# Half-width normalizing, transposing and copying of the first six tiles in a pre-norm attention kernel

### What is the reference?

```python
n = (x - mean(x)) / sqrt(var(x) + 1e-5)
K, Q, V = n @ Wk, n @ Wq, n @ Wv
scores = where(causal, Q @ K.T / sqrt(1024), -inf)
x = x + softmax(scores) @ V
n2 = (x - mean(x)) / sqrt(var(x) + 1e-5)
s = max(amax(abs(n2), -1), 1e-6) / 127          # per row
acc = clip(round(n2 / s), -128, 127) @ weight_q.T
y = x + acc * s * weight_scale + bias
```

### What was edited?

In the first six tiles the normalize and the copy out are split into two instructions of 512 columns, and the transposes into two sets of four with a semaphore step each; the two halves go to the two PSUM banks, where before whole tiles took turns. The first rows are loaded ahead of the identity. The numbers of idle turns change, and the order of the early value products and of ScalarE's early list changes: the first half of the last weight pair moves behind the transposes of tile 4, and `rstd(5)` behind the copies of groups 4 to 7. Nothing changes from tile 6 on.

```diff
--- before.py
+++ after.py
@@ -220,19 +220,24 @@
             if n > 0:
                 eng.wait_ge(sem[name], n)
 
+
+        def pieces(n):
+            return n + min(n, NTA)
+
         def wait_x(eng, t):
             eng.wait_ge(sem[f"d_x{t % NX}"], 16 * (t // NX + 1))
 
         def sync_program(sy):
-            sy.dma_start(ident[:], ident_h).then_inc(sem["d_ident"], 16)
             for t in range(NT):
                 if t in (4, 5):
 
                     sy.wait_ge(sem[f"d_wv{(4, 6)[t - 4]}"], 16)
                 if t >= NX:
-                    sy.wait_ge(sem["s_xn"], t - NX + 1)
+                    sy.wait_ge(sem["s_xn"], pieces(t - NX + 1))
                 sy.dma_start(xbuf[t % NX][:], x_h[t * 128:(t + 1) * 128, :]).then_inc(
                     sem[f"d_x{t % NX}"], 16)
+                if t == 0:
+                    sy.dma_start(ident[:], ident_h).then_inc(sem["d_ident"], 16)
 
             sy.wait_ge(sem["d_wk3"], 16)
             sy.dma_start(mask[:], mask_h).then_inc(sem["d_mask"], 16)
@@ -323,9 +328,19 @@
 
         def tensor_program(te):
             def transposes(t):
-                te.wait_ge(sem["s_xn"], t + 1)
-
-                wait(te, "s_xnT0", min(t - 1, NTA))
+                if t < NTA:
+
+                    for hf in range(2):
+                        te.wait_ge(sem["s_xn"], 2 * t + hf + 1)
+
+                        wait(te, "s_xnT0", 2 * (t - 1) + hf + 1 if t > 0 else 0)
+                        for c in range(hf * KC // 2, (hf + 1) * KC // 2):
+                            ins = te.transpose(psT(hf)[:, c * 128:(c + 1) * 128],
+                                               xnbuf[t % 3][:, c * 128:(c + 1) * 128], ident[:])
+                        ins.then_inc(sem["s_trx"], 1)
+                    return
+                te.wait_ge(sem["s_xn"], pieces(t + 1))
+                te.wait_ge(sem["s_xnT0"], 2 * NTA)
                 wait(te, "s_xnT", t - 1 - NTA)
                 for c in range(KC):
                     ins = te.transpose(psT(t % 2)[:, c * 128:(c + 1) * 128],
@@ -372,7 +387,7 @@
 
                 te.wait_ge(sem[f"d_wv{sl * 4 + q}"], 16)
                 for t in tiles:
-                    te.wait_ge(sem["s_xnT0"], t + 1)
+                    te.wait_ge(sem["s_xnT0"], 2 * t + q // 2 + 1)
                     g = sl * NT0 + t
                     if q == 0:
                         bank_free(g)
@@ -384,36 +399,34 @@
                         ins.then_inc(sem["s_grp"], 1)
 
             te.wait_ge(sem["d_ident"], 16)
-            idle_turns(75)
+            idle_turns(68)
             transposes(0)
-            idle_turns(16)
+            idle_turns(8)
             first_values(0, 0, (0,))
-            idle_turns(18)
+            idle_turns(20)
             first_values(0, 1, (0,))
             transposes(1)
-            idle_turns(15)
+            idle_turns(6)
             first_values(0, 0, (1,))
             first_values(0, 1, (1,))
-            idle_turns(8)
+            idle_turns(10)
             transposes(2)
             first_values(0, 2, (0, 1))
-            first_values(0, 3, (0, 1))
-            for q in range(4):
+            for q in range(3):
                 first_values(0, q, (2,))
+            first_values(0, 3, (0, 1, 2))
             transposes(3)
             first_values(1, 0, (0, 1, 2))
-            first_values(1, 1, (0, 1, 2))
             for q in range(4):
                 first_values(0, q, (3,))
             first_values(1, 0, (3,))
-            first_values(1, 1, (3,))
+            first_values(1, 1, (0, 1, 2, 3))
             first_values(1, 2, (0, 1, 2, 3))
-            first_values(1, 3, (0, 1))
             transposes(4)
-            first_values(1, 3, (2, 3))
+            first_values(1, 3, (0, 1, 2, 3))
             for t in range(NT0, NT):
                 if t < NTA:
-                    te.wait_ge(sem["s_xnT0"], t + 1)
+                    te.wait_ge(sem["s_xnT0"], 2 * (t + 1))
                 else:
                     te.wait_ge(sem["s_xnT"], t + 1 - NTA)
                 group(2 * t)
@@ -551,12 +564,15 @@
             def normalize(t):
                 stt = st1[t % 4]
                 v.wait_ge(sem["s_rstd"], t + 1)
-                wait(v, "s_trx", t - 2)
-                v.tensor_scalar(xnbuf[t % 3][:], xbuf[t % NX][:], stt[:, 12:13], stt[:, 17:18],
-                                ALU.subtract, ALU.mult).then_inc(sem["s_xn"], 1)
+                wait(v, "s_trx", pieces(t - 2) if t > 2 else 0)
+                n = 2 if t < NTA else 1
+                for hf in range(n):
+                    cols = slice(hf * D // n, (hf + 1) * D // n)
+                    v.tensor_scalar(xnbuf[t % 3][:, cols], xbuf[t % NX][:, cols], stt[:, 12:13],
+                                    stt[:, 17:18], ALU.subtract, ALU.mult).then_inc(sem["s_xn"], 1)
 
             def copy_out(t):
-                v.wait_ge(sem["s_trx"], t + 1)
+                v.wait_ge(sem["s_trx"], pieces(t + 1))
                 v.tensor_copy(
                     xnT[:].rearrange("p (c s) -> p c s", s=S)[:, :, t * 128:(t + 1) * 128],
                     psBF[:].rearrange("p (q c u) -> p q c u", q=2, u=128)[:, t % 2]
@@ -739,24 +755,24 @@
                     s.copy(grp_dst(*groups[g]), psQ(g % NQB)).then_inc(sem["s_evV"], 1)
 
             def copy_out(t):
-                s.wait_ge(sem["s_trx"], t + 1)
-                s.copy(xnT[:].rearrange("p (c s) -> p c s", s=S)[:, :, t * 128:(t + 1) * 128],
-                       psBF[:].rearrange("p (q c u) -> p q c u", q=2, u=128)[:, t % 2]
-                       ).then_inc(sem["s_xnT0"], 1)
+                for hf in range(2):
+                    cs = slice(hf * KC // 2, (hf + 1) * KC // 2)
+                    s.wait_ge(sem["s_trx"], 2 * t + hf + 1)
+                    s.copy(xnT[:].rearrange("p (c s) -> p c s", s=S)[:, cs,
+                                                                     t * 128:(t + 1) * 128],
+                           psBF[:].rearrange("p (q c u) -> p q c u", q=2, u=128)[:, hf, cs]
+                           ).then_inc(sem["s_xnT0"], 1)
 
             for t in range(NT0):
                 rstd(t)
-                if t < NT0 - 1:
-                    copy_out(t)
-            copy_values((0, 1))
-            copy_out(NT0 - 1)
-            copy_values((2, 3))
-            rstd(NT0)
-            copy_values((4, 5))
-            copy_out(NT0)
-            rstd(NT0 + 1)
-            copy_values((6, 7))
-            copy_out(NT0 + 1)
+                copy_out(t)
+            copy_values((0, 1, 2))
+            rstd(4)
+            copy_values((3,))
+            copy_out(4)
+            copy_values((4, 5, 6, 7))
+            rstd(5)
+            copy_out(5)
 
             rstd(NT0 + 2)
             for t in range(NT0, NT):
```

### What does the profiler show before the change?

One profiled execution on the slowest core, in us unless ns is written; L12 is line 12 of the kernel. 1 busy time (PEld: TensorE's weight loads), 2 busy tenths in 40 slices (PEclk: granted clock), 3 DMA queues, 4 the chain that ended last, 5 costly groups with the idle time before them and its releaser, 6 DMA issues.

```text
span 343.8 us, 5579 instructions; the slowest of 8 cores (342.7 to 343.8 us)
## 1 busy us (share of the span) xinstructions
PE 330.5 (96%) x1780; PEld 161.7 (47%) x1780; DVE 198.8 (58%) x369; ACT 115.9 (34%) x216; POOL 84.1 (24%) x52
## 2 busy tenths in 40 slices
PE   6798999999999999999999999999999999999993
PEld 6643555554444444444454444444445444444441
DVE  1625777720544443422445378777887878778873
ACT  1345543431000000220365243443443434533850
POOL 5005100001000000000102055343455534352573
PEclk9999999999999999999999999999999999999998
DMA  6997999966100000080143157765677665697325
GB/s 153 223 180 227 246 238 232 176 172 187 59 0 3 0 0 2 0 151 38 33 86 101 31 114 166 150 157 142 134 165 186 131 182 115 144 174 156 61 111 194
DMA packets 44732, 43.16 MB, mean 126 GB/s; under 512 B 34080, under 2 KB 34080, under 8 KB 44704
## 3 DMA queue, kind: packets, MB, share of 16 engines
q1 hardware_dynamic: 40336, 34.41, 40.9%
q0 software_dynamic: 4368, 8.39, 13.7%
HBM read 31.52 MB, written 8.39 MB: 116 GB/s over the span
## 4 chain that ended last, share of the span: by engine, by line
PE 86%; DMA 8%; DVE 2%; issue 1%; POOL 1%; SPq 1%; ACT 0%; DVEq 0%; ACTq 0%; POOLq 0%
PE psF L347 25%; PE psF L457 17%; PE psF L473 15%; PE psBF L493 13%; PE psBF L440 8%; DMA wv_sb<-wv 5%; PE psF L361 3%; PE psF L493 3%; DMA xbuf<-x 2%; PE psBF L331 2%; DMA AT_sb<-A_sb 1%; POOL wv_sb L291 1%; DVE st L546 0%; DVE st L582 0%; SPq L256 0%
## 5 line engine op out<-in xcount | busy, mean ns | idle before, releaser
L306 POOL TENSOR_TENSOR x1b<-x,bb_sb 128x1024 f32<-128x1024 f32 x15 | 35.3, 2351 | 164.3 <-DVE x L617 164.3
L473 PE MATMUL psF<-Vt,AT_sb 128*128 128x512 bf16 x272 | 61.3, 379 | 0.3 <-DMA AT_sb<-A_sb 0.3
L457 PE MATMUL psF<-xnT,QT 128*128 128x512 bf16 (+3 forms) x320 | 61.4, 347 | 0.0
L794 ACT ACTIVATE A_sb<-psF,st 128x1024 bf16<-128x1024 f32 (+7 forms) x24 | 20.6, 859 | 84.4 <-DVE st L586 79.0
L493 PE MATMUL psBF<-wqt_sb,xqT 128*128 128x512 bf16 x208 | 47.3, 379 | 0.3 <-DVE xqT L714 0.3
L457 PEld LDWEIGHTS psF<-xnT,QT 128*128 128x128 bf16 x320 | 30.2, 98 | 30.5
L347 PE MATMUL psF<-wv_sb,xnT 128*128 128x512 bf16 x192 | 43.4, 379 | 0.5 <-ACT xnT L743 0.5
L473 PEld LDWEIGHTS psF<-Vt,AT_sb 128*128 128x128 bf16 x272 | 25.9, 98 | 30.0 <-issue 0.7
L313 POOL TENSOR_TENSOR outf<-t,x1b 128x1024 f32<-128x1024 f32 x13 | 30.6, 2352 | 17.6 <-DVE t L647 16.9
L617 DVE SCALAR_TENSOR_TENSOR x<-psF,st,xr 128x512 f32<-128x512 f32 x32 | 23.3, 746 | 16.5 <-PE psF L473 16.3
L582 DVE TENSOR_REDUCE st<-psF 128x1 f32<-128x1024 f32 (+7 forms) x24 | 21.5, 911 | 18.5 <-PE psF L457 12.5
(11 more groups left out here) (70 smaller groups left out, 312.0 us busy)
## 6 DMA issues: line engine op xcount, KB each, us to landing
xbuf<-x SPq DMA_DIRECT2D x16, 512.0 KB, 11.6
xr<-x SPq DMA_DIRECT2D x16, 512.0 KB, 5.5
y<-outf SPq DMA_DIRECT2D x15, 512.0 KB, 3.5
wv_sb<-wv POOLq DMA_DIRECT2D x8, 256.0 KB, 15.6
wqT_sb<-wqT POOLq DMA_DIRECT2D x4, 512.0 KB, 27.4
wkT_sb<-wkT POOLq DMA_DIRECT2D x4, 512.0 KB, 30.8
wqt_sb<-wqt POOLq DMA_DIRECT2D x1, 2048.0 KB, 9.4
wsb_sb<-wsb SPq DMA_DIRECT2D x1, 512.0 KB, 4.1
```

Source lines behind the costliest of these rows:

```text
L306: g.tensor_add(x1b_of(h)[:], x1[h % 2][:], bb[:]).then_inc(sem["s_x1b"], 1)
L457: ins = te.matmul(psS[k][:, b:b + n], QT[:, kc * S + ti * 128: kc * S + (ti + 1) * 128], xnT[:, c0:c0 + n], start=(kc == 0), stop=(kc == K ...
L473: ins = te.matmul(psMM[:, sl * 512:(sl + 1) * 512], AT_sb[h % 2][:, jj, :], Vt[:, jj * D + sl * 512: jj * D + (sl + 1) * 512], start=(jj = ...
L794: s.activation(A_sb[i % 2][:, lo * 128:hi * 128], psS[k][:, 0:(hi - lo) * 128], AF.Exp, scale=1.0 / 32.0, bias=stt[:, 2:3], accum_out=stt[ ...
```

### How long did it take before?

| what | before |
|---|---|
| time, median of 3 (lowest, highest) | 345.29 us (345.23, 345.43) |
| profiled execution: time, span of the slowest core | 345.34 us, 343.8 us |
| TensorE matmuls busy | 330.5 us (96%) |
| VectorE busy | 198.8 us (58%) |
| ScalarE busy | 115.9 us (34%) |
| granted clock, 0 to 72 us | 1.00 |
| TensorE busy in 24 to 30 us, 30 to 36 us | 5.91 us, 4.75 us of 6 |

### Did it help?

The edit cost 0.57% of the run time.

The changed kernel took 347.5 us (347.06 to 347.75, 6 runs) beside 345.36 us (345.01 to 347.04) for the kernel before on the same chip: 1.0057 times as long, 95% interval 1.0041 to 1.0073. It is slower by about 2.0 us.

The account below looks back on a forecast made before the run. The prediction took TensorE to bound the kernel nearly everywhere, except near 30 us, where it waits for tile 4. Its sum was +1.1 us for tile 5's hole and -0.3 for earlier rows: +0.8, 346.1 us, range 344.9 to 346.9.

Parts of the forecast that it names:

- the hole at tile 5: Before tile 5's transposes: TensorE idles as the reciprocal deviation waits behind four copies; 1.1 us with the second half's wait.
- the gain of the halves: At tile 4: first half ready about 0.4 us sooner, but eight matmuls instead of four then last to about 32.75 us.
- The gain of the earlier rows: At the start: loading the first rows earlier brings the whole supply a little sooner, perhaps 0.3 us gained.
- the new turns and order of tiles 0 to 3: Before tile 4: the changed idle turns and early order should cost nothing, vanishing in TensorE's wait for tile 4.
- The strongest way to a faster kernel: Tile 4's rows land 1 us sooner, copies start sooner too: 344.4 us; any faster result had chance 0.18.

### Why was the prediction right in direction and wrong in size?

The forecast was slower by 0.8 us (346.1 us, 344.9 to 346.9); it was 347.5 us, 0.57% or 2.0 us slower, outside the range. **The main cause is the one that was named: ScalarE's two steps for tile 5's reciprocal deviation stand behind four group copies, and TensorE stands idle for tile 5.** With these two steps put back ahead of the copies, and nothing else, the kernel took 1.0011 times the kernel before instead of 1.0057. With this move alone in the kernel before, over two copies there, it took 1.0034, 1.2 us more.

- **The step that failed is the size of the hole at tile 5: 1.1 us in the sum, 1.8 us measured.** From the first full group to the transposes of tile 5 it went from 1.73 to 3.25 us, and from there to the next group from 0.44 to 0.72 us (means of eight cores): 1.52 + 0.28 = 1.80. Of the 0.7 us missed, 0.5 us are a late start of VectorE: the sum took 0.1 us from ScalarE's last step to VectorE, the kernel before shows 0.18, and the changed kernel 0.60, on every core. The other 0.2 us are the wait between the two halves, 0.28 us where the sum had 0.1. Five idle instructions at the head of VectorE's list, in the kernel before, produce the same gap at the same tile; it comes from instructions having moved along in the list, not from the arithmetic. The kernel before has this late start too, three VectorE instructions further, in the statistics of tile 6 (0.53 us instead of 0.10), where TensorE does not wait for it; the change moved tile 5's normalize to its place.
- **That the gain of the halves would be spent on the products moved behind tile 4's transposes held in the main.** The transposes of tile 4 came 0.39 us sooner and the first full group 0.20 us sooner: behind the transposes stood eight products, 1.7 us, instead of four. With the loads as before and tile 5's two steps ahead of the copies, but the halves, the turns, the product order and the rest of ScalarE's order as changed, it was 0.48 and 0.07 us beside the kernel before with tile 5's two steps moved alone, and the kernel was 0.29% slower than the kernel before.
- **The gain of the earlier rows was right in sign and too small for its place.** 0.3 us was allowed. Tile 4's rows landed 0.6 us sooner (26.33 beside 26.94 us). With the identity ahead again the kernel was slower, 1.0082 against 1.0057 times the kernel before, and with tile 5's two steps put back, too, 1.0029 against 1.0011; each pair of intervals overlaps a little, and the landing times, 27.64 and 27.35 us against 26.71 us on the same chip, carry the reading. Not all of it reached the end, since on all eight cores the products, not tile 4's halves, were last before the transposes of tile 4.
- **A term was missing at the end of the program.** The sum had nothing for it. Behind TensorE's end 0.4 us came on top in the mean: on seven of the eight cores VectorE's last additions ran beside GpSimd's last one and took 1.7 to 1.8 us instead of 1.3. GpSimd was late because the store it waits for took 3.27 to 3.40 us to land, instead of 2.64 to 2.76, with an instruction packet moved in this time. This goes together in every trace: in all 38 core traces, of five kernels with halves, in which such a packet falls into this store, the store takes 3.19 to 3.40 us and the first of VectorE's two additions 1.01 to 1.24 us; in the other 26, two of them with halves, it is 2.64 to 2.86 and 0.68 to 0.69 us. No run moved the packet alone, so the cause is read from the traces and not shown by an experiment; why the packet falls there stays open.
- **That the new turns and order of tiles 0 to 3 would vanish in the wait for tile 4 did not hold.** The first transposes came 0.85 us later in the mean (11.15 beside 10.30 us), and on all eight cores a product waited 0.71 us for a bank, because ScalarE copied the first group out behind tile 3's halves and no longer ahead of them. No wait for tile 4 of over 0.15 us was left on any core to swallow this. The first full group was still 0.20 us sooner in the mean, but tile 4's transposes might have begun about 0.5 us sooner yet: this is an estimate from tile 4's first half, normalized at 30.25 us on the slowest core, 0.25 us for the step to TensorE as in the kernel before, and the transposes at 31.06 us (0.2 to 0.9 us on the eight cores). No run undoes this order alone.
- The strongest way to a faster kernel, tile 4's rows landing 1 us sooner, came about by 0.6 us, but the copies ahead of tile 5's steps took it back.

Added up: +1.80 for tile 5, -0.20 for the sooner start, +0.4 at the end, about 2.0 us, where the forecast had +1.1 and -0.3. The cause and the direction were foreseen; the late start of VectorE and the longer end were not.

### What carries over to other kernels?

On an engine that works its list in order, look up what each two-step computation holds up before moving it behind copies: with the steps ahead of the four copies TensorE waited for none of these copies in the trace, and with the steps behind them it stood idle at tile 5. When a chain is cut into halves, follow it past the point where it gets faster, to the work that was moved behind it to fill the time. And after a change that adds instructions, compare the gaps between a release and the start that follows, instruction by instruction: one may have grown in a place that the change does not touch. The trace before the change can already hold it a few instructions away, where nothing waits for it.

### What did the runs show of the hardware that was not expected?

VectorE can start 0.4 us late, with nothing in the profile to wait for, at a fixed place in its list. Counted from the first entry that the trace has, with the semaphore waits, this was the 60th entry on all eight cores of seven kernels: the statistics of tile 6 in the two with 881 entries, and tile 5's normalize in the one with five idle instructions more and in the four with halves (0.57 to 0.60 us behind its release, instead of 0.18). In the eighth, with halves and eight idle instructions, the 60th entry stands right behind another of its kind and shows no gap. Other late starts of 0.3 to 0.5 us, on all cores, stand at the 188th, 444th, 572nd, 700th and 828th entries, each a whole multiple of 128 behind the 60th, though no kernel shows one at every multiple; two more, in the kernel with five idle instructions, come three entries and one behind such a place. What the engine does in this time no run here shows. The Trainium skill, page "Runtime: NRT & Kernel Launch", section "Instruction fetch mechanics", says that each sequencer refills its instructions in blocks of 16 KiB by a queue of its own and that crossing a block is mostly hidden. The block size agrees with the profile's instruction queue (15 packets, 0.25 MB; in the trace each has 16,384 bytes); whether the late starts are such crossings stays open.

An addition on VectorE took longer while GpSimd was adding: with both reading and writing float32, VectorE's 128x512 addition took 1.20 us where GpSimd's ran for its first 0.65 us, and 0.68 us where it had ended.

A small load that was put behind a large one on the same queue landed late: 32 KB of identity, ahead of the rows, let TensorE begin at 3.17 us, and behind 512 KB of rows at 5.21 us (means of eight cores).
